# A mixture-of-experts tower on one core: packed table words, pad writes ahead of bias copies, two banks for the bias, late weights on one queue

**Profiler page.** The page is one execution under the profiler, slowest core; times in us unless marked ns, Lnnn a source line. Parts: engine busy times, 40 slices in busy tenths (PEclk is TensorE's granted clock), DMA queues, the critical chain, the costliest instruction groups (busy, mean ns, idle before and its releaser), DMA issues.

```text
span 370.3 us, 10161 instructions
## 1 busy us (share of the span) xinstructions
PE 277.0 (75%) x2498; PEld 229.3 (62%) x2498; DVE 260.2 (70%) x1011; ACT 169.5 (46%) x492; POOL 179.0 (48%) x323
## 2 busy tenths in 40 slices
PE   4978888999888823224669998699959997899500
PEld 1745656676665612113527998699949996799500
DVE  5766244589899697878605888488847885788546
ACT  2454633667767445101114665366535664466200
POOL 7023510202575777777501655247835864588400
PEclk9695969999999675555569999999998999999955
DMA  3899999900011111159996543134423343231096
GB/s 57 167 349 354 349 352 273 231 5 0 25 61 38 53 51 52 51 147 212 206 201 185 139 118 89 39 87 111 106 50 79 98 107 79 67 102 47 28 350 218
DMA packets 64364, 49.38 MB, mean 133 GB/s; under 512 B 7417, under 2 KB 60216, under 8 KB 64312
## 3 DMA queue, kind: packets, MB, share of 16 engines
q1 hardware_dynamic: 53386, 36.45, 37.5%
q0 software_dynamic: 4096, 8.53, 7.3%
q10 hardware_dynamic: 6830, 3.79, 4.7%
HBM read 30.46 MB, written 18.29 MB: 132 GB/s over the span
## 4 chain that ended last, share of the span: by engine, by line
PE 62%; DVE 20%; issue 6%; ACT 4%; DMA 3%; DVEq 2%; ACTq 1%; POOL 1%; SPq 0%; POOLq 0%
PE scores L856 8%; PE routed L866 8%; PE context L866 7%; PE turned L856 4%; PE projected L856 4%; PE scores L849 4%; PE scores L670 4%; PE scores L687 3%; DVE h L1613 3%; PE context L704 2%; PE scores L877 2%; PE scores L690 2%; PE projected L641 2%; DMA experts<-expert_outputs 1%; DVEq L1602 1%
## 5 line engine op out<-in xcount | busy, mean ns | idle before, releaser
L1140 ACT ACTIVATE stage_area<-scores,stage_area 128x128 f32<-128x128 f32 x128 | 47.0, 367 | 62.7 <-PE scores L856 58.3
L517 POOL DMA_INDIRECT dispatched_rows<-experts,pick_row x64 | 63.7, 995 | 24.8 <-issue 17.6
L549 POOL DMA_INDIRECT expert_outputs<-stage_area,block_rows_i x64 | 64.2, 1002 | 18.6 <-POOL block_rows_i L547 17.5
L856 PE MATMUL scores<-stage_area 128*128 128x128 f32 x256 | 52.8, 288 | 5.7 <-DVE stage_area L1565 5.6
L1134 ACT COPY stage_area<-experts 128x258 f32 x128 | 50.8, 398 | 8.6 <-DVE stage_area L1569 6.5
L856 PEld LDWEIGHTS scores<-stage_area 128*128 128x128 f32 x256 | 40.6, 198 | 7.7 <-DVE stage_area L1565 7.2
L1565 DVE COPY stage_area<-scores 128x128 f32<-128x128 f32 x128 | 35.9, 280 | 13.4 <-PE scores L849 13.4
L866 PE MATMUL routed<-experts,stage_area 128*128 x256 | 39.9, 279 | 3.9 <-ACT stage_area L1140 3.9
L544 POOL TENSOR_TENSOR rows_done<-block_rows,no_row 128x1 f32<-128x1 f32 x64 | 12.5, 196 | 56.2 <-DVE stage_area L1582 54.2
L866 PE MATMUL context<-experts,stage_area 128*128 x256 | 39.6, 277 | 0.0
L849 PE MATMUL scores<-ident,stage_area 128*128 128x128 f32 x128 | 35.2, 275 | 4.1 <-issue 4.1
(11 more groups left out here) (266 smaller groups left out, 591.5 us busy)
## 6 DMA issues: line engine op xcount, KB each, us to landing
experts<-in_L_ffn_W_dram SPq DMA_DIRECT2D x12, 1024.0 KB, 11.9
stage_area<-dispatched_rows SPq DMA_DIRECT2D x128, 66.0 KB
dispatched_rows<-pad_rows SPq DMA_DIRECT2D x4, 1056.0 KB
experts<-expert_outputs SPq DMA_DIRECT2D x4, 1024.0 KB, 8.9
dispatched_rows<-pad_rows SPq DMA_DIRECT2D x41, 66.0 KB
experts<-in_L_ffn_W_dram SPq DMA_DIRECT2D x2, 896.0 KB, 11.3
dispatched_rows<-pad_rows ACTq DMA_DIRECT2D x24, 66.0 KB
experts<-in_L_ffn_W_dram SPq DMA_DIRECT2D x10, 128.0 KB, 2.5
```

The costliest lines, as they stand in the source:

```text
L517: nc.gpsimd.indirect_dma_start(x_rows, bass.IndirectOffsetOnAxis(ap=pick_row[:, c % 2, q, j:j + 1], axis=0), payload[:, c % 2, q, j, :], N ...
L549: nc.gpsimd.indirect_dma_start(y_rows, bass.IndirectOffsetOnAxis(ap=block_rows_i[:, b:b + 1], axis=0), y_blocks[:, b, :], None).then_inc(s ...
L856: nc.tensor.matmul(h_bank[k][t % 2][:, 0:128], w1[:, k, :], xT_t[:, t % 2, :], start=True, stop=True).then_inc(s(f"h_ps{k}"), 1)
L1140: nc.scalar.activation(hT_t[:, t % 2, 0, :], h_bank[0][t % 2][:, 0:128], ACT.Relu, bias=w_now[:, t % W_BUFS, FF:FF + 1]).then_inc(s("hT0"), 1)
```

**Timings so far.**

- median of 3 runs: 370.43 us (369.68 to 370.84)
- profiled execution: 372.32 us, its span 370.3 us
- PE busy: 277.0 us (75%), 2498 matmuls
- DVE busy: 260.2 us (70%)
- ACT busy: 169.5 us (46%)
- chain that ended last: PE 62%, DVE 20%, issue 6%, ACT 4%, DMA 3%
- `tile` reads, SPq, stage_area<-dispatched_rows: x128, 66.0 KB each
- pads, dispatched_rows<-pad_rows: 41 by SPq, 24 by ACTq, 66.0 KB each

**Computes.**

```python
# N = 2048 tokens, d = 128, G = 8 groups, E = 8 experts in each, hidden width 256
logits1 = xt @ g1;                        v1, i1 = top_k(logits1, 2)
w1 = softmax(v1);                         c1 = sum(one_hot(i1, G) * w1[..., None], axis=1)
logits2 = einsum('td,gde->tge', xt, g2);  v2, i2 = top_k(logits2, 2)
w2 = softmax(v2);                         c2 = sum(one_hot(i2, E) * w2[..., None], axis=2)
h = relu(einsum('td,gedh->tgeh', xt, W1) + b1)
y = einsum('tgeh,gehd->tged', h, W2) + b2
out = einsum('tgd,tg->td', einsum('tged,tge->tgd', y, c2), c1)
# layer: h = h + ffn(layernorm(h))
```

**Modification.** The numbers of the experts are packed four to a word (6 bits each, 32 words), those of the blocks three to a word (7 bits, 43 words), by VectorE in floating point and then cast. Each engine loads its words once, and each task takes its field out by a shift and a mask (`field`). ScalarE issues the pads of 24 experts ahead of the first copy of the bias stage and those of 8 more after the last; SyncE issues 32 instead of 40. The bias stage alternates between two pairs of PSUM banks and two copies of the turned weights. The late weights of all nine experts are issued by SyncE as 18 halves, twelve between the first ring of rows and six behind it; the wait for them moves from task 16 to task 48. The spins go from 26 to 14.

```diff
--- before.py
+++ after.py
@@ -71,13 +71,16 @@
     NB = N * PICKS // P
     NT = NE + NB
     RING = 16
-    TURN = 32
-    WARM, SPINS = 5, 26
+    EXPERT_WORDS, EXPERT_BITS = 32, 6
+    BLOCK_WORDS, BLOCK_BITS = 43, 7
+    EXPERTS_FULL = 48
+    FIRST_ROWS = 4
+    WARM, SPINS = 5, 14
     W_BUFS = 4
     PR = 8
-    BY_SP = 5
+    BY_SP = 4
+    PADS_EARLY = 3
     LATE = 9
-    SOONER = 4
     assert T == P and D == P and FC == 2
 
     x_rows = nc.dram_tensor("dispatched_rows", [NE * REGION + P, ROWLEN], F32, kind="Internal").ap()
@@ -192,8 +195,8 @@
         wide = [take([P, CH, NE]) for i in range(2)]
         pick_max = take([P, HB, P])
 
-        again(BLOCKS + TILES)
-        combT = take([NE, 512])
+        again(BLOCKS + TILES - 2 * P)
+        combT = take([NE, 2, 512])
 
         again()
         weighed = take([P, 3, NE])
@@ -215,11 +218,13 @@
         x_t = take([P, RING, ROWLEN])
         xT_t = take([P, 2, P])
         hT_t = take([P, 2, FC, P])
-        tab_e = take([1, P], I32)
+        tab_e = take([1, EXPERT_WORDS], I32)
         tab_r = take([1, P], I32)
-        tab_b = take([1, P], I32)
+        tab_b = take([1, BLOCK_WORDS], I32)
         pad_at = take([1, NE], I32)
         block_last = take([1, NB], I32)
+        word_e = take([1, EXPERT_WORDS])
+        word_b = take([1, BLOCK_WORDS])
 
         y_in = experts[:].rearrange("p e w -> p (e w)")[:, 0:N * PICKS].rearrange("p (c n) -> p c n", c=NCH)
 
@@ -343,7 +348,16 @@
                               ).then_inc(s("experts_late"), 16)
 
         TABLES = 5
-        LATES = 4 + 2 * (LATE - SOONER)
+        LATES = 2 * LATE
+
+        def field(eng, words, t, bits, top):
+            k, last = t // len(words), (NT - 1) // len(words)
+            v = eng.snap(words[t % len(words)], min_val=0, max_val=top << (bits * last))
+            if k:
+                v = v >> (bits * k)
+            if k < last:
+                v = v & ((1 << bits) - 1)
+            return nc.s_assert_within(v, 0, top, skip_runtime_bounds_check_because="the word was packed from numbers not over top")
 
         block = ctx.enter_context(nc.Block())
 
@@ -403,10 +417,13 @@
                 sp.wait_ge(s(f"dispatched{k}"), 16 * PICKS * sum(ROUTED[k::2]))
             sp.wait_ge(s("combine"), RC)
             for r in range(RING):
+                if r == RING - 2:
+                    sp.wait_ge(s("bias_ps"), NCH)
                 rows_in(0, r)
-                k = r - (RING - 2 * (LATE - SOONER))
-                if k >= 0:
-                    late_half(sp, NE - LATE + SOONER + k // 2, k % 2)
+                if r >= FIRST_ROWS:
+                    late_half(sp, NE - LATE + (r - FIRST_ROWS) // 2, (r - FIRST_ROWS) % 2)
+            for k in range(RING - FIRST_ROWS, 2 * LATE):
+                late_half(sp, NE - LATE + k // 2, k % 2)
             sp.wait_ge(s("padded_rest"), 16 * (NE - 2 * PR))
             with sp.Fori(1, NT // RING) as it:
                 sp.load(row_regs, tab_r[0:1, bass.ds(it * RING, RING)])
@@ -825,24 +842,27 @@
             nc.tensor.matmul(RB[0:1, 384:384 + NB], ones[:, 0:1], block_le[:], start=True, stop=True
                              ).then_inc(s("tab_ps"), 1)
 
+            def combine_turned(c):
+                pe.wait_ge(s("combine"), c + 1)
+                ge(pe, "combT", c - 1)
+                for q in range(CH):
+                    ins = nc.tensor.transpose(scores[0:NE, 2 * (c % 2), 128 * q:128 * q + 128],
+                                              combine[:, c * CH + q, :], ident[:])
+                ins.then_inc(s("combT_ps"), 1)
+
             def biases(c):
-
-                pe.wait_ge(s("combine"), c + 1)
-
-                ge(pe, "combT", c)
+                pe.wait_ge(s("combT"), c + 1)
+                ge(pe, "bias_added", c - 1)
                 for q in range(CH):
-                    ins = nc.tensor.transpose(scores[:, 0, :][0:NE, 128 * q:128 * q + 128], combine[:, c * CH + q, :], ident[:])
-                ins.then_inc(s("combT_ps"), 1)
-                pe.wait_ge(s("combT"), c + 1)
-                ge(pe, "bias_added", c)
-                for q in range(CH):
-                    ins = nc.tensor.matmul(scores[:, 1, :][:, 128 * q:128 * q + 128], combT[:, 128 * q:128 * q + 128], b2_sb[:],
-                                           start=True, stop=True)
+                    ins = nc.tensor.matmul(scores[:, 1 + 2 * (c % 2), 128 * q:128 * q + 128],
+                                           combT[:, c % 2, 128 * q:128 * q + 128], b2_sb[:], start=True, stop=True)
                 ins.then_inc(s("bias_ps"), 1)
 
+            combine_turned(0)
             for c in range(NCH):
+                if c + 1 < NCH:
+                    combine_turned(c + 1)
                 biases(c)
-
 
             def task_in(t):
                 pe.wait_ge(s(f"tile_loaded{t % RING}"), 16 * (t // RING + 1))
@@ -857,8 +877,7 @@
                                      stop=True).then_inc(s(f"h_ps{k}"), 1)
 
             def task_down(t):
-                e = pe.snap(regs[t % TURN], min_val=0, max_val=NE - 1)
-
+                e = field(pe, regs, t, EXPERT_BITS, NE - 1)
                 ge(pe, "y_summed", t - 1)
                 w2 = experts[:, bass.ds(e, 1), FF + FC:EW].squeeze(1).rearrange("p (c d) -> p c d", c=FC)
                 for k in range(FC):
@@ -867,11 +886,11 @@
                                            start=(k == 0), stop=(k == FC - 1))
                 ins.then_inc(s("y_ps"), 1)
 
-            regs = [pe.alloc_register(f"expert_p{r}") for r in range(TURN)]
+            regs = [pe.alloc_register(f"expert_p{r}") for r in range(EXPERT_WORDS)]
             pe.wait_ge(s("table_ready"), TABLES)
             pe.wait_ge(s("experts_in"), 16 * 2 * -(-(NE - LATE) // E))
             pe.wait_ge(s("bias_added"), NCH)
-            pe.load(regs, tab_e[0:1, 0:TURN])
+            pe.load(regs, tab_e[0:1, :])
             pe.wait_ge(s("nearly_sent"), 1)
             for i in range(SPINS):
                 nc.tensor.matmul(scores[:, 2, :], ones[:], ones[:].unsqueeze(1).broadcast_to([P, 4, P]), start=True,
@@ -883,9 +902,7 @@
             task_in(2)
             task_up(1)
             for t in range(1, NT):
-                if t % TURN == 0:
-                    pe.load(regs, tab_e[0:1, t:t + TURN])
-                if t == RING:
+                if t == EXPERTS_FULL:
                     pe.wait_ge(s("experts_late"), 16 * LATES)
                 if t + 2 < NT:
                     task_in(t + 2)
@@ -1101,34 +1118,37 @@
 
             def combT_copy(c):
                 act.wait_ge(s("combT_ps"), c + 1)
-                ge(act, "bias_ps", c)
-                nc.scalar.copy(combT[:], scores[0:NE, 0, :]).then_inc(s("combT"), 1)
+                ge(act, "bias_ps", c - 1)
+                nc.scalar.copy(combT[:, c % 2, :], scores[0:NE, 2 * (c % 2), :]).then_inc(s("combT"), 1)
 
             act.wait_ge(s("table_ready"), 1)
-            regs = [act.alloc_register(f"expert{r}") for r in range(TURN)]
+            regs = [act.alloc_register(f"expert{r}") for r in range(EXPERT_WORDS)]
+
+            def pads(k):
+                lo = (BY_SP + k) * PR
+                act.load(regs[0:PR], pad_at[0:1, lo:lo + PR])
+                for r in range(PR):
+                    row = act.snap(regs[r], min_val=0, max_val=NE * REGION - P)
+                    act.dma_start(x_rows[bass.ds(row, P), :], pad_rows[:]).then_inc(s("padded_rest"), 16)
+
+            for k in range(PADS_EARLY):
+                pads(k)
             for c in range(NCH):
                 combT_copy(c)
-                if c < NCH - 1:
-                    lo = BY_SP * PR + c * PR
-                    act.load(regs[0:PR], pad_at[0:1, lo:lo + PR])
-                    for r in range(PR):
-                        row = act.snap(regs[r], min_val=0, max_val=NE * REGION - P)
-                        act.dma_start(x_rows[bass.ds(row, P), :], pad_rows[:]).then_inc(s("padded_rest"), 16)
+            for k in range(PADS_EARLY, NE // PR - BY_SP):
+                pads(k)
 
             act.wait_ge(s("table_ready"), TABLES)
             act.wait_ge(s("experts_in"), 16 * 2 * -(-(NE - LATE) // E))
             act.wait_ge(s("b1T"), 2 * FC)
-            act.wait_ge(s("dispatched0"), 16 * PICKS * sum(ROUTED[0::2]))
-            for g in range((NE - LATE) // E, G):
-                weights_in(act, g, max(0, NE - LATE - g * E), min(E, NE - LATE + SOONER - g * E), "experts_late")
-            act.wait_ge(s("dispatched1"), 16 * PICKS * sum(ROUTED[1::2]))
+            for k in range(2):
+                act.wait_ge(s(f"dispatched{k}"), 16 * PICKS * sum(ROUTED[k::2]))
             nc.scalar.copy(experts[:, NE - LATE:NE, FF:FF + FC], b1_late[:]).then_inc(s("b1_late_here"), 1)
 
             AHEAD = W_BUFS - 1
 
             def w1_copy(t):
-                e = act.snap(regs[t % TURN], min_val=0, max_val=NE - 1)
-
+                e = field(act, regs, t, EXPERT_BITS, NE - 1)
                 ge(act, "hT0", t - W_BUFS + 1)
```

(34 more changed lines are left out.)

**After the run.** Run time went down by 3.1%.

The kernel takes 358.98 us (357.91 to 360.07) beside 370.63 us of the kernel before: a ratio of 0.969, interval 0.9655 to 0.9725, so 11.6 us less. The profiled execution after was the fastest of its four (357.91 us, span 356.1 us) and that of before was above its median, so the two traces differ by 14.2 us; terms read from them are shares of that.

The account below looks back on a forecast made before the run. TensorE was taken to set the loop's pace, busy 10.00 of 10 us at 1.0 us a task. Sum: 370.4 - 13.2 (reloads) - 3.5 (start) + 0.7 (added operations, late weights) = 354.4 us, range 347 to 361.

Parts of the forecast that it names:

- The main cause: Task loop: packed words remove three register reloads, each with TensorE standing still 4.4 us, 13.2 us in all.
- The register operations: Task loop: one or two added per task on three engines, mostly hidden; 0.7 us allowed together with late weights.
- short stall near task 16: Task loop: six more late weight transfers between first and second ring of rows may stall it, within the 0.7 us.
- The rival: Task loop: sequencers without slack, shift and mask cost 0.15 us in each of 128 tasks, 19 us; about 373 us; chance slower 0.06.
- The start of the loop: Stage ahead of the task loop: shorter spins, with packing's cost given back by the bias stage, gain 3.5 us.
- packing's vector operations: Ahead of the combine weights: some eight small operations add about 2 us, which two banks in the bias stage give back.
- Twelve spins fewer: TensorE's spins just ahead of the loop: twelve removed at the mean of 0.27 us save 3.3 us.

**Why the prediction was nearly right in its sum and wrong in its terms.**

The time fell from 370.63 to 358.98 us (ratio 0.969), within the range and 4.6 us above the 354.4 us forecast. Its main cause is that the packed words remove three reloads of registers from the loop over the tasks, which took 150.9 us before and 135.8 us after; against it, the stage ahead of the loop took 1.4 us more. The terms went as follows.

**The main cause held.** The prediction said that the reloads of 32 registers on ScalarE, TensorE and VectorE, three times in the loop, are what the packed words remove. They are: with the packed words alone, the table of pad rows kept at a multiple of eight words, the kernel took 358.46 us (ratio 0.9634) with a loop of 136.2 us. With everything but the packed words the loop was 149.8 us.

**The size of that term was too small.** It took 13.2 us, three times the 4.4 us that TensorE stood idle in three pieces near task 32. A stretch of 12 us over the reload holds 62 matmuls where 105 would have gone through at 1.03 us a task, so a reload cost 4.9 us and three of them 14.7 us (an estimate from the first). Idle pieces understate a stall in which the tasks between them are not at full pace either; the instruction count of the stretch gives the whole. The loop's 15.1 us lie close to it, but in part by luck. In the profiled execution before, TensorE had the lower clock level for 3.5 us behind the second reload (granted clock 0.83 from 275 to 285 us, 1.00 after), worth some 1.7 us (estimated from the starts of the tasks there). The kernel with everything but the packed words has the reloads and no such fall, and its loop is 14.0 us longer than that of the full change.

**The register operations hide for the most part.** The prediction allowed 0.7 us for shift and mask and for the late weights. In two stretches of the loop after, TensorE is busy for 10.00 of 10 us with 88 or 89 matmuls, and VectorE for 8.91 to 9.50. Apart from the reloads and what followed them, the tasks of the loop after started some 1.3 us later in all (estimated from the starts of the transposes in the two traces, 2.5 us against 1.2 us above 1.03 us a task). The rival, 0.15 us a task on the sequencers, did not come about. The short stall near task 16 that was feared from the late weights is absent in the full change, which starts its loop late; with an earlier start, by the filler told of below, TensorE waits there for 0.74 us.

**The start of the loop was the step that failed.** It counted 3.5 us of gain from shorter spins and an earlier bias stage. The stage from the table matmul to the first task took 1.4 us more (34.5 to 35.9 us). Most of the miss has one cause: packing shortened the tables in front of the table of pad rows and so moved it to an odd word of its memory area, and a register load of eight words from there took 1.85 to 2.65 us on ScalarE's stream where it had been 0.59 to 0.95 us. Three such loads stood ahead of the first copy of the bias stage. With five words of filler that put the table at a multiple of eight words again, and moved nothing else but three small tables behind it, these three took 3.3 us in place of 7.3, the stage 31.9 us, 2.6 less than in the kernel before, and the time fell to 355.94 us, ratio 0.9577 (0.9531 to 0.9622) beside 0.969 (0.9655 to 0.9725). In the kernel with the packed words alone the same filler took the time from 364.95 to 358.46 us (ratio 0.9805 to 0.9634), and SyncE's 40 pad writes, which nobody had touched, from 31.99 to 25.82 us. The Trainium skill, SBUF — State Buffer, section Operand start alignment, asks that an operand start at a multiple of its element size, which both places do, and says that its rule is about legality, not speed; these runs add a price in time for a register load. The Trainium skill, Runtime: NRT & Kernel Launch, section Instruction fetch mechanics, gives about 200 ns a register for register loads, even in bulk, a figure for loads from HBM. From SBUF, the memory on the chip, these traces show 32 words in 2.02 to 2.25 us, 63 to 70 ns each, eight words at a multiple of eight in 0.55 to 1.49 us, 70 to 190 ns each, and only eight words at the odd place, 1.85 to 2.93 us or 230 to 370 ns each, lie above that figure. That packing's vector operations slow the stage is true too, but small: from the table matmul to the first turning of combine weights it is 4.4 us before and 5.3 us after, where 2 us had been counted.

**The spins were priced at a mean of two clocks.** Twelve spins fewer were to save 3.3 us, at the mean of 0.27 us. The spins went from 7.12 to 5.81 us, 1.3 us less. The windows view over the spins, before and then after (the stretch's length, then PE's column; the granted clock is the third number from the end):

```profile
189.00:196.00 7.00, 6.67 (x25) 2.77 (x26) 0.00 (x0) 1.23 (x4) 0.00 (x0) 0.78 0.80 219
```

```profile
191.00:197.00 6.00, 5.70 (x15) 2.04 (x15) 0.00 (x0) 1.02 (x3) 0.00 (x0) 0.53 0.85 209
```

Before, TensorE was on the lower level (1.2 GHz) for the first spins and then on the upper (2.4 GHz): the granted clock was 0.78 in the mean. After, it was 0.53: all but the last one or two of the 14 spins ran on the lower level, 0.43 us apart, and the clock rose just ahead of the first task. What is cut are the fast spins at the end, 0.22 us apart; with 26 spins in the full change they cost 2.6 us. The other 1.3 us went because the clock rose later: 2.8 us behind the start of the spins before, 5.4 us after, and 26 spins took 8.40 us in the full change where they had taken 7.12. Why it rose later is open. The longer idle time ahead of the spins (4.40 us, 3.25 before) is not enough of a reason: with the packed words alone and the filler, 26 spins behind 3.24 us of idle time took 8.42 us.

**One reason of mine fell.** From the two traces I held the 24 pads ahead of the first copy to be why the stage ended late. With the pads put back between the copies, and the table still at the odd word, the stage took 39.3 us, 3.4 more than in the full change, and the kernel 361.06 us. The order of the pads with the two banks, the moved late weights and the shorter spins is a gain: everything but the packed words took 369.17 us, ratio 0.9915 (0.9879 to 0.995), with a stage of 31.1 us in place of 34.5. Of these 3.4 us the spins are 2.0 (7.12 to 5.09 us); how the other three parts share the rest was not taken apart.

What stays open: whether it is the odd word or the distance from a multiple of eight words that makes the load slow. Only word 12435 and words eight, sixteen and so on behind it were compared with multiples of eight.

**What to carry to other kernels.**

When a table shrinks, look at what lies behind it: everything that engines load into registers from there has moved, and a load can cost more than twice what it did; compare the duration of every untouched load and the span of every untouched series of transfers between the two traces. Take such a duration from the view of the instruction's line: a chain of waits shows only the part of it that lies behind the event before. Price a stall by the work that did not pass in the stretch, not by the idle pieces alone. And price a removed instruction at the clock of those that are cut, not at the mean of its group.

**What the runs showed of the hardware that was not expected.**

- A register load of eight 4-byte words took 0.55 to 1.49 us with its table at a multiple of eight words of the area, and 1.85 to 2.93 us with it 5 words earlier. The first load of each kernel, ahead of the pad writes, parts them most clearly: 0.73 to 0.75 us against 1.99 to 2.03 us.
- It is not the traffic alone: the same loads, among the same pad writes, became fast again with only the tables moved.
- The reloads of 32 words in the loop before, from multiples of eight words, took 2.02 to 2.25 us on three engines, no more than eight words from the odd place; one word, on GpSimd, took 0.29 us in the median.
- A shift and a mask for each of 128 tasks on three engines left TensorE's 1.03 us a task as it was in the median, with VectorE busy for about 90% of the loop.
